# A new order of each engine's work in a scan unit: step matmuls first, the third turn a unit later

### What is the reference?

```python
# layer 0: deformable 3x3 convolution
xn = group_norm(x)
offset, mask = conv3x3(xn, w_off) + b_off, sigmoid(conv3x3(xn, w_mask) + b_mask)
samp = sum over 4 corners of gather(xn, corner) * bilinear_weight * mask     # 9 taps per pixel
x = x + einsum("bcnhw,ocn->bohw", samp, w_conv)

# layer 1: selective state-space block (4 scan directions k, 256 inner channels, 16 states) + conv block
xc = silu(depthwise3x3(in_proj(layernorm(group_norm(x)))))
dts = softplus(dt_w @ dtr + dt_b)                       # step sizes, per direction
for each position l, state n:                            # in scan order of direction k
    h = exp(dts * A[n]) * h + dts * xs * B[n];  y += h * C[n]
y = layernorm(sum of 4 directions) * silu(z);  x = x + out_proj(y) + channel_attention_conv(...)
```

### Which lines change?

Six edits, all inside the units:

- PE: `spread_c` and both halves of `step_sizes` go straight behind `spread_b`. Then come turn 2 of tile t-1 (which was the last item of the unit before), `convolve` of tile t-1, turn 0, turn 1, the product of the fast states, and the flag. Behind the flag only the wait for `flag_set` and the branch are left.
- ACT: evacuate 2 of tile t-1 stands first. The decays stand ahead of weigh 1. `soft` is one call: Abs and Relu of both halves, then one Exp and one Ln over 128x1024 in place of two each over 128x512. Then evacuate 0, weigh 2, evacuate 1, flag.
- DVE: weigh 0, and the index and weights of the next tile behind it, move from the unit's start to behind L908; `add_tile` moves from ahead of L920 to behind it.
- The T banks rotate: group m of a tile uses bank (par + m) % 2, so successive groups alternate, and a turn waits for the evacuation of the group two before it.
- After the last unit of an image turn 2, evacuate 2 and `convolve` of the last tile are done by themselves.
- The prologue's turns use the rotated banks too; its order stays.

```diff
-            def soft(b, k, c, par, j):
+            def soft(b, k, c, par):
...
                 act.wait_ge(S["unit_done"], unit - 1 + SEED["unit_done"])
-                act.activation(e, psum[:, Z_BANK + j, :], ACT.Abs, bias=bias)
-                act.activation(r, psum[:, Z_BANK + j, :], ACT.Relu, bias=bias).then_inc(S["z_used"], 1)
+                for j in range(2):
+                    e, l, sq, r, u = bufs(par, j)
+                    bias = wt("dt_b")[:, 2 * k + j:2 * k + j + 1]
+                    act.wait_ge(S["z_done"], 2 * unit + j + 1)
+                    act.activation(e, psum[:, Z_BANK + j, :], ACT.Abs, bias=bias)
+                    act.activation(r, psum[:, Z_BANK + j, :], ACT.Relu, bias=bias).then_inc(S["z_used"], 1)
                 act.drain()
-                act.activation(e, e, ACT.Exp, scale=-1.0)
+                act.activation(e2, e2, ACT.Exp, scale=-1.0)
                 act.drain()
-                act.activation(l, e, ACT.Ln, bias=one[:, 0:1]).then_inc(S["soft_ready"], 1)
+                act.activation(l2, e2, ACT.Ln, bias=one[:, 0:1]).then_inc(S["soft_ready"], 2)
...
-                    if with_next and 1 in BY_ACT:
-                        weigh(b + 1, t, par, 1)
+                    if with_next and not is_(t, 0):
+                        evacuate(b + 1, t - 1, 1 - par, 2)
...
                     if with_next:
-                        evacuate(b + 1, t, 0)
+                        weigh(b + 1, t, par, 1)
                     if after:
-                        soft(b, *after, 1 - par, 0)
+                        soft(b, *after, 1 - par)
                     if with_next:
-                        evacuate(b + 1, t, 1)
+                        evacuate(b + 1, t, par, 0)
                         weigh(b + 1, t, par, 2)
-                    if after:
-                        soft(b, *after, 1 - par, 1)
+                        evacuate(b + 1, t, par, 1)
...
-                    if with_next:
-                        weigh(b + 1, t, par, 0)
                     e2, l2, sq2, r2, u2 = both(par)
...
                     v.tensor_scalar(fast[:, :], fast[:, :], EXACT_ZERO, None, ALU.is_lt).then_inc(S["flag_in"], 1)
                     if with_next:
-                        if not is_(t, 0):
-                            add_tile(b + 1, t - 1)
-                        if 1 not in BY_ACT:
-                            weigh(b + 1, t, par, 1)
+                        weigh(b + 1, t, par, 0)
+                    if with_next and after:
+
+                        v.wait_ge(S["weighted_a"], (b * TILES + t) * len(BY_ACT) + SEED["weighted_a"])
+                        own_wait(v)
+                        indices(t + 1, 1 - par)
+                        weights(t + 1, 1 - par)
...
-                pe.wait_ge(S["t_used"], group - (m > 0) + SEED["t_used"])
+                pe.wait_ge(S["t_used"], group - 1 + SEED["t_used"])
...
                     spread_b(0, 0)
+                    spread_c(0, 0)
+                    if after:
+                        step_sizes(b, *after)
                     if with_next:
                         if not is_(t, 0):
+                            turn(b + 1, t - 1, 1 - par, 2)
                             convolve(b + 1, t - 1)
                         turn(b + 1, t, par, 0)
-                    spread_c(0, 0)
+                        turn(b + 1, t, par, 1)
...
-                    if after:
-                        step_sizes(b, *after, [0])
-
...
-                    if with_next:
-
-                        turn(b + 1, t, par, 1)
-                    if after:
-                        step_sizes(b, *after, [1])
-                    if with_next:
-                        turn(b + 1, t, par, 2)
```

More of the change, by code:

```diff
@@ L425, in mask_exp, with evacuate @@
                 act.activation(mask, mask, ACT.Exp, scale=-1.0).then_inc(S["mask_exp"], 1)
-            def evacuate(a, t, m):
+            def evacuate(a, t, par, m):
                 tile = a * TILES + t
@@ L447, in weigh @@
                 last.then_inc(S["weighted_a"], 1)
-            def soft(b, k, c, par, j):
+            def soft(b, k, c, par):
                 unit = (b * K + k) * PARTS + c
-                e, l, sq, r, u = bufs(par, j)
-                bias = wt("dt_b")[:, 2 * k + j:2 * k + j + 1]
-                act.wait_ge(S["z_done"], 2 * unit + j + 1)
+                e2, l2, sq2, r2, u2 = both(par)
                 act.wait_ge(S["unit_done"], unit - 1 + SEED["unit_done"])
-                act.activation(e, psum[:, Z_BANK + j, :], ACT.Abs, bias=bias)
-                act.activation(r, psum[:, Z_BANK + j, :], ACT.Relu, bias=bias).then_inc(S["z_used"], 1)
+                for j in range(2):
[4 more added lines that the diff above has]
+                    act.activation(r, psum[:, Z_BANK + j, :], ACT.Relu, bias=bias).then_inc(S["z_used"], 1)
                 act.drain()
-                act.activation(e, e, ACT.Exp, scale=-1.0)
+                act.activation(e2, e2, ACT.Exp, scale=-1.0)
                 act.drain()
-                act.activation(l, e, ACT.Ln, bias=one[:, 0:1]).then_inc(S["soft_ready"], 1)
+                act.activation(l2, e2, ACT.Ln, bias=one[:, 0:1]).then_inc(S["soft_ready"], 2)
             def layer1(b, with_next):
@@ L553, in unit_of @@
                                 decays(n, bass.ds(n, 1), j)
-                    if with_next:
-                        evacuate(b + 1, t, 2)
                 exp_and_log()
-                for j in range(2):
-                    soft(b, 0, 0, 0, j)
+                soft(b, 0, 0, 0)
                 walk(act, unit_of)
+                if with_next:
+                    evacuate(b + 1, TILES - 1, 1, 2)
                 for s in range(CH + 1):
@@ L608, in prologue_tile @@
                 for m in range(GROUPS):
-                    evacuate(0, t, m)
+                    evacuate(0, t, par, m)
             walk_tiles(act, prologue_tile)
@@ L897, in unit_of @@
                     v.drain()
+                    v.tensor_mul(fast[:, :], least[:, :], decay_max[:, 2 * k:2 * k + 2])
+                    v.tensor_mul(local2(u2, k), local2(r2, k), part2_of(inner_x, k, c))
+                    v.drain()
+                    v.tensor_scalar(fast[:, :], fast[:, :], EXACT_ZERO, None, ALU.is_lt).then_inc(S["flag_in"], 1)
+                    if with_next:
+                        weigh(b + 1, t, par, 0)
                     if with_next and after:
@@ L904, in unit_of @@
                         weights(t + 1, 1 - par)
-                    v.tensor_mul(fast[:, :], least[:, :], decay_max[:, 2 * k:2 * k + 2])
-                    v.tensor_mul(local2(u2, k), local2(r2, k), part2_of(inner_x, k, c))
-                    v.drain()
-                    v.tensor_scalar(fast[:, :], fast[:, :], EXACT_ZERO, None, ALU.is_lt).then_inc(S["flag_in"], 1)
-                    if with_next:
-                        if not is_(t, 0):
-                            add_tile(b + 1, t - 1)
-                        if 1 not in BY_ACT:
-                            weigh(b + 1, t, par, 1)
                     def scans(step, n):
@@ L920, in scans @@
                         v.tensor_mul(linear2(l2), in_scan_order2(u2, k), in_scan_order2(spread(B_BANK), k)).then_inc(S["b_used"], 1)
+                        if first and with_next and not is_(t, 0):
+                            add_tile(b + 1, t - 1)
                         v.drain()
@@ L1097, in turn @@
                     for q in range(CORNERS):
-                        last = pe.matmul(psum[:, T_BANK + m % 2, n * TILE:(n + 1) * TILE],
+                        last = pe.matmul(psum[:, T_BANK + (par + m) % 2, n * TILE:(n + 1) * TILE],
                                          corners[:, (n * CORNERS + q) * C:(n * CORNERS + q + 1) * C], ident,
@@ L1246, in layer1 @@
                     own_wait(pe)
+                    turn(b + 1, TILES - 1, 1, 2)
                     convolve(b + 1, TILES - 1)
```

6 lines of the change are left out of this document (2 added, 4 removed).

### What did one profiled run look like?

One profiled execution on the slowest core, in us unless ns is written; L12 is line 12 of the kernel. 1 busy time (PEld: TensorE's weight loads), 2 busy tenths in 40 slices (PEclk: granted clock), 3 DMA queues, 4 the chain that ended last, 5 costly groups with the idle time before them and its releaser, 6 DMA issues.

```text
span 17316.8 us, 195473 instructions
## 1 busy us (share of the span) xinstructions
PE 13233.5 (76%) x48256; PEld 7576.2 (44%) x48256; DVE 11342.2 (65%) x15030; ACT 9996.2 (58%) x22003; POOL 5298.9 (31%) x4760
## 2 busy tenths in 40 slices
PE   5778778787787877878777787877878777787766
PEld 4444444444444344443444444444443444434422
DVE  3584775847668485774857758476584856848575
ACT  1375664747657475674756647466574755747533
POOL 6441431414224042341413314143240422404100
PEclk7878888797887978878788887888879788797867
DMA  5442332423234142332323323232242323414100
GB/s 163 114 115 76 98 95 79 115 72 103 80 94 115 60 115 70 104 110 64 115 71 103 102 73 115 79 96 87 86 116 64 110 73 101 116 59 115 57 7 12
DMA packets 661942, 1557.08 MB, mean 90 GB/s; under 512 B 76952, under 2 KB 347484, under 8 KB 650588
## 3 DMA queue, kind: packets, MB, share of 16 engines
q0 software_dynamic: 368640, 1208.25, 24.3%
q1 hardware_dynamic: 290012, 302.96, 5.8%
q10 hardware_dynamic: 2304, 33.56, 0.5%
HBM read 1338.32 MB, written 206.14 MB: 89 GB/s over the span
## 4 chain that ended last, share of the span: by engine, by line
PE 62%; ACT 16%; issue 8%; DVE 6%; ACTq 4%; POOL 2%; DMA 1%; DVEq 1%; SPq 0%; POOLq 0%
PE psum L1098 12%; PE psum L1108 9%; ACT arena L446 9%; PE psum L1289 6%; PE psum L1164 6%; PE psum L1194 5%; PE psum L1298 4%; PE psum L1199 3%; PE psum L1211 3%; PE psum L1117 2%; ACTq L459 2%; PE psum L1068 2%; ACT arena L457 2%; ACT arena L460 2%; POOL arena L700 2%
## 5 line engine op out<-in xcount | busy, mean ns | idle before, releaser
L650 POOL DMA_INDIRECT gathered<-cell_table,index_now x2880 | 3179.3, 1104 | 4137.7 <-PE psum L1098 1941.8
L1098 PE MATMUL psum<-pack,arena 128*128 128x128 f32 x6912 | 1530.9, 407 | 2487.5 <-ACT arena L446 2245.9
L1098 PEld LDWEIGHTS psum<-pack,arena 128*128 128x128 f32 x6912 | 1325.9, 216 | 2882.1 <-issue 2881.4
L650 POOL DMA_INDIRECT arena<-cell_table,index_now x1440 | 1628.9, 1131 | 2333.3 <-PE psum L1098 2031.2
L1108 PEld LDWEIGHTS psum<-samples_t,pack 128*128 128x128 f32 x9216 | 1628.6, 275 | 642.5 <-issue 621.5
L446 ACT ACTIVATE gathered<-gathered,weight_now 128x128 f32<-128x128 f32 x5760 | 1735.4, 388 | 27.9 <-issue 27.9
L1108 PE MATMUL psum<-samples_t,pack 128*128 128x128 f32 x9216 | 1733.2, 367 | 15.2 <-ACT samples_t L433 15.2
L446 ACT ACTIVATE arena<-arena,weight_now 128x128 f32<-128x128 f32 x5760 | 1734.2, 390 | 0.0
L433 ACT COPY samples_t<-psum 128x384 f32<-128x384 f32 x1536 | 725.3, 472 | 1733.3 <-PE psum L1098 1502.5
L1098 PE MATMUL psum<-pack,gathered 128*128 128x128 f32 x11520 | 1545.3, 287 | 59.7 <-DVE gathered L829 59.7
L1194 PE MATMUL psum<-arena,pack 64*128 (+1 forms) x1024 | 937.1, 1012 | 663.1 <-issue 478.3
(11 more groups left out here) (165 smaller groups left out, 20934.0 us busy)
## 6 DMA issues: line engine op xcount, KB each, us to landing
cell_table<-arena SPq DMA_DIRECT2D x64, 2112.5 KB
gathered<-cell_table,index_now POOLq DMA_INDIRECT x2880, 3.6
arena<-in_x SPq DMA_DIRECT2D x16, 2048.0 KB, 7.7
image<-in_x SPq DMA_DIRECT2D x16, 2048.0 KB, 8.3
x_dram<-image SPq DMA_DIRECT2D x16, 2048.0 KB, 10.3
arena<-x_dram SPq DMA_DIRECT2D x16, 2048.0 KB, 8.6
out<-arena ACTq DMA_DIRECT2D x16, 2048.0 KB, 7.2
arena<-cell_table,index_now POOLq DMA_INDIRECT x1728, 3.7
```

Of the source, the lines that this page charges most:

```text
L650: pool.indirect_dma_start(gathered[m][:, n * CORNERS * C:(n + 1) * CORNERS * C], None, table, bass.IndirectOffsetOnAxis(ap=index_now[:, pa ...
L1098: last = pe.matmul(psum[:, T_BANK + m % 2, n * TILE:(n + 1) * TILE], corners[:, (n * CORNERS + q) * C:(n * CORNERS + q + 1) * C], ident, s ...
```

### What were the times without the change?

| | |
|---|---|
| median of 3 runs | 17,334.62 us (17,319.32 to 17,342.92) |
| the profiled execution | 17,319.04 us; span of its trace 17,316.8 us |
| busy in the span | PE 13,233.5 us (76%), DVE 11,342.2 (65%), ACT 9,996.2 (58%), POOL 5,298.9 (31%) |
| granted TensorE clock, mean | 0.823 of full speed |
| chain that ended last, by engine | PE 62%, ACT 16%, issue 8%, DVE 6% |

### Did it help?

The kernel now needs 2.3% less time.

The changed kernel takes 16,940.8 us (median of 4 runs, 16,917 to 16,948), and the kernel before takes 17,337.9 us beside it: ratio 0.977, 95% interval 0.975 to 0.979. That is 397 us faster. The sum had 292; the time lies 89 us under the 17,030 forecast. The profiled execution of the changed kernel has a span of 16,915.1 us.

The account below looks back on a forecast made before the run. No engine was full; waits between PE and ACT held the 20.59 us units. Units of 19.95 us save 20.5 us an image, less 1 at its end: 15 x (20.5 - 1) = 292 us, giving 17,030 us (range 16,740 to 17,400).

Parts of the forecast that it names:

- the ring between PE and ACT: PE and ACT hand the unit back and forth, turn 2 waiting for weigh 2; PE waits 149.5 us in image 1.
- the signs named: Trace signs expected, among them two kinds of spreads, L942 waiting for the flag, PE waiting 3.6 to 4.2 us for DVE's release.
- DVE's list, mean unit: DVE's own floor per unit: 18.6 us even, 20.1 odd, mean 19.35, including a 0.2 us loss for moving weigh 0.
- late flag and convolve, mean unit: Cost of low starts added to DVE's floor: 0.5 of units at 1.2 us each, making the mean unit 19.95 us.
- end of an image: Turn 2 of the last tile waits for `flag_set`, but weigh 2 holds it as before; 1 us of loss taken.
- The clock: PE's idle before the next release sends units into the low level: share 0.5, costing 1.2 us each, between 0.7 and 2.0.
- the one on idle time: A low unit leaves PE idle only 1.8 us, so the next starts low in 0.2 of cases; otherwise 0.8.
- that rival, 17,315: Every unit starts low at 1.2 us: a unit takes 20.55 us, 17,315 us in all, no change; chance 0.08.
- The flag's place: Flag behind turn 1 on PE, ready at 11.6 or 12.5 us, before DVE's L942 at 13.7 or 15.0: nothing lost.
- The zeros: Terms priced at 0: merged Exp and Ln, since soft ends 4 us early; rotated banks, since convolve waits anyway.
- DVE sets every unit: Rival: low starts hide in the round's 3 us to spare, a unit takes 19.35 us, 16,740 us; chance 0.17.
- Slower: the low level lasts: Rival: low level lasts into turn 1 and the last product, 3.5 us a low unit, 17,580 us; chance 0.17.

Follow-up runs that it names:

- the kernel with the twelve products: Changed kernel plus twelve 128 x 128 products nobody reads, on PE between the flag product and its wait for the flag: 16,762.1 us, ratio 0.968.
- DVE's order undone: Changed kernel with DVE's list in the order of before, PE's and ACT's new orders kept: 17,178.0 us, ratio 0.991.
- turn 2 in its own unit: Changed kernel with turn 2 back on PE at its own unit's end, behind the flag product; evacuate 2 stays: 17,298.5 us, ratio 0.999.
- step sizes first: Kernel before with only PE's spread of C and both step-size matmuls moved right behind the spread of B: 17,491.0 us, ratio 1.009.
- one sum less: Kernel with the flag product ahead of turn 1, leaving out DVE's second sum in every unit: 16,267.8 us, ratio 0.939.
- the early flag and the late add: Changed kernel with the flag product ahead of turn 1 and DVE's add of the tile behind the scans: 16,557.7 us, ratio 0.956.
- DVE's order alone: Kernel before with DVE's new order and nothing else: 18,089.3 us, ratio 1.044.

### Why was the prediction right, and where not?

**The mechanism** held: the ring between PE and ACT was cut, DVE's list sets the units that start at the high level, and a low start makes the flag late and the unit longer. Units of even k take 18.30 us where the step sizes run high and 18.75 where they run low. Those of odd k take 20.75 low (224 units) and 19.66 high (one unit; 19.84 over 160 of them in the kernel with the twelve products). Of the signs named, one came smaller: PE's wait for DVE's release is its largest, but 2.2 us and not 3.6 to 4.2.

| term | forecast | measured |
|---|---|---|
| DVE's list, mean unit | 19.35 us | 19.02 (8,845 / 465) |
| late flag and convolve, mean unit | 0.60 | 0.62 (289 / 465) |
| mean unit | 19.95 | 19.64 |
| end of an image | 1 us lost | 4.0 lost (3.0 + 0.97, as the forecast counts 32 units and the rows 31 steps) |
| sum | 292 us | 402 in the spans |

**DVE's list was mis-sized, its change in sign too.** The guess was a loss of 0.2 us a unit, between +0.86 and -0.86. Measured, the list went from 19.23 us (8,942 / 465) to 19.02, a gain of 0.21. The gap before weigh 0 was that of the unit's head, 0.6 us now at L887, and weigh 0 has hardly any gap in the middle of the list; the one at L816 (140 us) went from the list of waits. Gaps too short for that list grew by 81 us against this. The two units read in the earlier trace rows stood at 19.12 us without their waits, 0.1 under the mean of before. This term is worth some 158 us (0.33 x 480) against the sum; the end of an image takes 45 of it back (3.0 x 15).

**The clock: wrong in share and in size, right in the product by luck.** Half of the units were to start low, at 1.2 us each. It was 392 of 465, with 0.64 us of wait for the flag in each. The step that failed is the one on idle time: a unit that starts low was to leave PE only 1.8 us before the next spread, and to send the next into the low level in 0.2 of cases, by the prologue's turns. It did leave 2.0 us on average, but the next unit's step sizes were low in 311 of 377 cases; in the rows above PE waits 1.83 us, and the step sizes behind are low (3.78 us). Behind a unit at the high level PE's idle was 3.1 us, where 3.6 to 4.2 were expected, and 71 of 73 next units were low. Over the fifteen images it is 2.2 us on average (1,019 us in 463 waits). The size of a low start was taken for spreads and step sizes together (4.0 us); the first spread was still fast in most units (381 of 465; 1.09 above), and the level was up again by turn 0 (1.50). The Trainium skill, page "TensorE: Matmul & The Clock Gate", section "HAM oscillation — how this bites in real kernels", describes a loop in which a long enough wait in each turn sends TensorE back to its low clock, so that every turn starts cold. The trace agrees for the step sizes of most units (392 of 465), behind waits of 2.2 us on average. The time of that rival, 17,315, did not follow, because a low unit cost 0.64 us of wait and not 1.2.

**The flag's place was seen, and priced at nothing** in a fast unit (11.6 or 12.5 us against 13.7 or 15.0). That was right: 0.08 us in the units at the high level. A low start was priced through the same place, at 0.8 or 0.6 us if spreads and step sizes run low; in such units the wait was 0.41 us (even k) and 0.81 (odd k). Moving the flag back ahead of turn 1, where it stood before, was worth 292 us, with the step sizes still low in 363 of 465 units.

**Two slips in its readings** change nothing: all 32 of image 1's turns 2 took 2.8 us, not 29, and the 4.9 us for the decays' end in even k should be 4.7 by its own rows (3.4 + 1.3).

**The convolve's wait** (424.6 us, DVE's largest in the units) was missing from the list of waits; it was contained in the mean unit of before, so the sum didn't suffer. It is what decides four of the part experiments: DVE's order undone, turn 2 in its own unit, step sizes first, and one sum less.

**The zeros** for Exp and Ln and for the banks held: undoing them took 25 and 53 us off, not on. Waits of weigh 1 and 2 for gathers come to 26 us in the whole program. The granted clock is 0.82, well over 0.7.

**The rivals.** "DVE sets every unit" was not this kernel, but it is the one with the early flag and the late add, and lower than priced: 16,558 us, not 16,740. "Slower: the low level lasts": turn 1 and L1212 were partly low in some units (2.58 and 1.67 us above), but a late flag never took more than 2.6 us from DVE (L939 in the changed kernel).

### What carries over to other kernels?

In a ring of engines, edits don't add: DVE's order alone and the step sizes first alone were each slower than the kernel before, and yet DVE's order taken out of the changed kernel cost 237 us. When one engine's list is to become the bound, sum its waits over the whole trace, not over one image, and put the small product that it waits for (a flag) ahead of the large ones that wait for a third engine. Split the units by kind before taking a mean: here those of even k had nearly all of the gain. A low clock costs only what someone waits for; take away the waiter's dependence first, and then look whether warming still pays.

### What did the runs show of the hardware?

- Twelve products that nobody reads, in PE's idle time, raised the granted clock from 0.849 to 0.908 of full speed (whole program) and made the kernel 179 us faster; where DVE no longer waited for the flag or the convolve in the units, the same products changed nothing (16,561.6 against 16,557.7).
- After an idle time of 1.83 us the first spread was still fast (1.09 us, granted clock 1.00), the next slower (1.80, clock 0.53), and the step sizes behind it low (3.78 us for four pieces, clock 0.50; 1.98 at the high level in the kernel with the twelve products): the level fell within the work that followed the wait.
- The idle time that DVE shows before its first instruction of a unit stays at the unit's head whichever instruction stands there: 0.73 us on average before L829, 0.61 before L887.
